# Softmax denominators by a VectorE reduction, and a reordered setup, in a fused cross-attention and mixture kernel

**Profile.** How to read it: one execution, slowest core, us unless ns; L and a number is a source line. 1 busy time by engine, 2 the same in 40 slices (tenths; PEclk the granted TensorE clock), 3 DMA queues, 4 the chain that set the end, 5 groups by cost and what they waited for, 6 DMA issues and landing times.

```text
span 1358.4 us, 28858 instructions
## 1 busy us (share of the span) xinstructions
PE 1298.7 (96%) x9996; PEld 1255.3 (92%) x9996; DVE 892.6 (66%) x1709; ACT 842.0 (62%) x1875; POOL 570.9 (42%) x489
## 2 busy tenths in 40 slices
PE   7899998899999899999979999799999999999997
PEld 5777777899999899999979999799999999999996
DVE  3556775575555567768685533277777888777884
ACT  6787776433443343444535655388888888888884
POOL 3433577247643333553442177213333333333334
PEclk9999999999999999999978999899999999999999
DMA  9332422466667867876543256367777777777774
GB/s 311 100 112 99 141 73 81 149 173 169 182 161 201 248 189 217 222 216 173 169 141 116 87 176 225 107 211 223 233 244 237 230 228 221 227 242 241 232 228 84
DMA packets 133870, 248.56 MB, mean 183 GB/s; under 512 B 18496, under 2 KB 111024, under 8 KB 119472
## 3 DMA queue, kind: packets, MB, share of 16 engines
q1 hardware_dynamic: 100752, 197.92, 43.1%
q0 software_dynamic: 32608, 49.70, 17.4%
q10 hardware_dynamic: 448, 0.17, 0.1%
HBM read 170.03 MB, written 73.52 MB: 179 GB/s over the span
## 4 chain that ended last, share of the span: by engine, by line
PE 74%; ACT 10%; POOL 6%; DMA 3%; issue 3%; DVE 2%; SPq 1%; POOLq 0%; ACTq 0%; DVEq 0%
PE bank L719 63%; ACT area L947 6%; POOL xs L1753 5%; PE bank L683 3%; PE bank L625 3%; DMA xr<-xs 1%; PE bank L760 1%; ACT area L940 1%; ACT AR L920 1%; ACT xt L927 1%; PE bank L571 1%; PE bank L615 1%; PE bank L672 1%; DMA mask<-in_mask 1%; PE bank L563 0%
## 5 line engine op out<-in xcount | busy, mean ns | idle before, releaser
L719 PE MATMUL bank<-x_h,w_h 128*128 128x256 f32 x1392 | 404.5, 291 | 1.3 <-DVE x_l L1322 0.7
L719 PE MATMUL bank<-x_h,w_l 128*128 128x256 f32 x1392 | 396.9, 285 | 0.0
L719 PE MATMUL bank<-x_l,w_h 128*128 128x256 f32 x1392 | 396.7, 285 | 0.0
L719 PE MATMUL bank<-w_h,h_h 128*128 128x256 f32 x1392 | 394.7, 284 | 0.0
L719 PE MATMUL bank<-w_l,h_h 128*128 128x256 f32 x1392 | 394.0, 283 | 0.0
L719 PE MATMUL bank<-w_h,h_l 128*128 128x256 f32 x1392 | 394.0, 283 | 0.0
L1317 DVE TENSOR_TENSOR w_l<-raw,w_h 128x1024 fp32r<-128x1024 f32 x224 | 264.9, 1237 | 18.5 <-ACT w_h L901 18.5
L719 PEld LDWEIGHTS bank<-x_h,w_h 128*128 128x128 f32 x1392 | 270.5, 194 | 1.8 <-DVE x_l L1322 1.0
L719 PEld LDWEIGHTS bank<-x_l,w_h 128*128 128x128 f32 x1392 | 270.4, 194 | 0.0
L719 PEld LDWEIGHTS bank<-x_h,w_l 128*128 128x128 f32 x1392 | 269.8, 194 | 0.0
L719 PEld LDWEIGHTS bank<-w_h,h_l 128*128 128x128 f32 x1392 | 267.3, 192 | 0.0
(11 more groups left out here) (227 smaller groups left out, 1700.7 us busy)
## 6 DMA issues: line engine op xcount, KB each, us to landing
raw<-in_W1b SPq DMA_DIRECT2D x39, 1024.0 KB
raw<-in_W2b SPq DMA_DIRECT2D x39, 1024.0 KB, 5.2
xr<-xs SPq DMA_DIRECT2D x71, 256.0 KB, 5.0
xs<-fill SPq DMA_DIRECT2D x26, 680.0 KB, 8.2
raw<-in_W1a SPq DMA_DIRECT2D x16, 1024.0 KB
raw<-in_W2a SPq DMA_DIRECT2D x16, 1024.0 KB, 5.8
b2b<-in_b SPq DMA_DIRECT2D x39, 128.0 KB, 4.5
X<-in_x SPq DMA_DIRECT2D x4, 1024.0 KB, 11.0
```

Of the source, the lines that this page charges most:

```text
L719: last = mm(dst, lhs(c, p), rhs(c, q), start=(c == 0 and n == 0), stop=(c == chunks - 1 and n == 2))
```

**Starting point.**

| what | before |
|---|---|
| median of 3 runs | 1364.41 us |
| the profiled execution, its own time | 1360.01 us |
| its span | 1358.4 us |
| granted TensorE clock, mean | 0.98 |
| PE busy (matmul) | 1298.7 us (96%) |
| DVE busy (VectorE) | 892.6 us (66%) |
| ACT busy (ScalarE) | 842.0 us (62%) |
| POOL busy (GpSimd) | 570.9 us (42%) |
| chain, by engine | PE 74%, ACT 10%, POOL 6%, DMA 3%, issue 3%, DVE 2% |
| chain, ACT area L947 (the exponentials) | 6% |
| chain, DMA mask<-in_mask | 1% |

**Task.**

```python
# x: (4, 1024, 256), ctx: (4, 77, 256), mask: (4, 77), 8 heads of 64
def _cross_attn(text, img, mask, ln_gamma, null_kv, Wq, Wkv, Wo, out_gamma):
    x = _ln(text, ln_gamma)
    q = (x @ Wq).reshape(b, n, h, dh).transpose(0, 2, 1, 3)
    k, v = jnp.split(img @ Wkv, 2, axis=-1)
    ...                                       # a null key and value ahead: 78 keys
    sim = jnp.einsum('bhid,bhjd->bhij', q * sc, k * sc)
    sim = jnp.where(m[:, None, None, :], sim, -jnp.finfo(sim.dtype).max)
    attn = jax.nn.softmax(sim, axis=-1)
    out = jnp.einsum('bhij,bhjd->bhid', attn, v)
    return _ln(out @ Wo, out_gamma)
...
attended = _cross_attn(text, img, mask, ln_gamma, null_kv, Wq, Wkv, Wo, out_gamma)
activated = jnp.tanh(attended) + text
moe_out = _moe(activated, probs, w_gate, w1, w2)      # 8 experts, top 2
x = x + jnp.tanh(moe_out + activated)
x = x + _L0_ffn_ref(_layernorm(x), ...)               # 8 experts, top 2, one shared
```

**Modification.** The exponentials no longer accumulate their sums; VectorE adds each tile's 8 heads with one reduction ahead of the reciprocal. In the setup, the mask operation moves behind the statistics of the first batch. The value product writes banks 0, 3, 4 and 5 instead of 0 to 3, so that its first two parts wait for no copy and its third waits for the copies of the first two folds; TensorE's wait for the copies of the values moves from ahead of the first scores to the first value fold.

```diff
+        KV_BANKS = ((0, 1, 2, 3), (0, 3, 4, 5))
...
             def kv_product(kv):
                 for q in range(NQ):
-                    if kv:
-                        pe.wait_ge(k_ev, q + 1)
+                    if kv and q == 2:
+                        pe.wait_ge(m_ev, 2)
                     for k in range(KC):
-                        last = mm(bank[q][:, 0:B * NCTX], ...
+                        last = mm(bank[KV_BANKS[kv][q]][:, 0:B * NCTX], ...
...
                     if n == 0:
                         pe.wait_ge(o_in_w, 16)
+                        pe.wait_ge(v_ev, NQ)
...
             kv_product(1)
             pe.wait_ge(consts, NCONST)
-            pe.wait_ge(v_ev, NQ)
             pe.wait_ge(m_ev, 4)
...
                         head = score[par][u][:, h * NK:(h + 1) * NK]
-                        last = A_(head, head, ACT.Exp, bias=smax[par][u][:, h:h + 1], accum_out=ssum[u][:, h:h + 1])
+                        last = A_(head, head, ACT.Exp, bias=smax[par][u][:, h:h + 1])
                     last.then_inc(exp_ready, 1)
...
             link(ve.memset(maskb[:], 0.0))
-            v.wait_ge(mask_in, 16)
-            link(ve.tensor_scalar(maskb[:, :, 1:NK], mask8[:].rearrange("p (b n) -> p b n", b=B), FMAX, -FMAX, ALU.mult,
-                                  ALU.add))
             v.wait_ge(q_in, 16)
...
                 def sums(u):
                     v.wait_ge(exp_ready, 2 * s - 1 + u)
+                    link(ve.tensor_reduce(ssum[u][:], score[1 - par][u][:, 0:SK].rearrange("p (h n) -> p h n", n=NK), AX.X, ALU.add))
                     if s >= 2:
                         v.wait_ge(prob_ready, 2 * s - 3 + u)
                     ve.reciprocal(srec[u][:], ssum[u][:]).then_inc(rec_ready, 1)
...
+            v.wait_ge(mask_in, 16)
+            link(ve.tensor_scalar(maskb[:, :, 1:NK], mask8[:].rearrange("p (b n) -> p b n", b=B), FMAX, -FMAX, ALU.mult,
+                                  ALU.add))
             text_shift(1, first_batch)
```

More of the change, by code:

```diff
@@ L552, in kv_product @@
                 for q in range(NQ):
-                    if kv:
-                        pe.wait_ge(k_ev, q + 1)
+                    if kv and q == 2:
+                        pe.wait_ge(m_ev, 2)
                     for k in range(KC):
-                        last = mm(bank[q][:, 0:B * NCTX], wkv[kv][:, k, q * P:(q + 1) * P], ctxT[:, k, :],
+                        last = mm(bank[KV_BANKS[kv][q]][:, 0:B * NCTX], wkv[kv][:, k, q * P:(q + 1) * P], ctxT[:, k, :],
                                   start=(k == 0), stop=(k == KC - 1))
@@ L855, in _, with of_batches @@
             act.wait_ge(kb_zero, 2)
-            def of_batches(q):
-                return bank[q][:, 0:B * NCTX].rearrange("p (b n) -> p b n", b=B)
+            def of_batches(kv, q):
+                return bank[KV_BANKS[kv][q]][:, 0:B * NCTX].rearrange("p (b n) -> p b n", b=B)
             for q in range(NQ):
@@ L864, in _ @@
                 act.wait_ge(kv_ps, q + 1)
-                A_(KB[0:DH, :, q, 1:NK], of_batches(q)[0:DH], ACT.Copy)
-                A_(KB[DH:P, :, q, NK + 1:2 * NK], of_batches(q)[DH:P], ACT.Copy).then_inc(k_ev, 1)
+                A_(KB[0:DH, :, q, 1:NK], of_batches(0, q)[0:DH], ACT.Copy)
+                A_(KB[DH:P, :, q, NK + 1:2 * NK], of_batches(0, q)[DH:P], ACT.Copy).then_inc(k_ev, 1)
             for q in range(NQ):
@@ L893, in _ @@
                 act.wait_ge(kv_ps, NQ + q + 1)
-                A_(VB[0:DH, :, q, o + 1:o + NK], of_batches(q)[0:DH], ACT.Copy)
-                A_(VB[DH:P, :, q, o + NK + 1:o + 2 * NK], of_batches(q)[DH:P], ACT.Copy).then_inc(v_ev, 1)
+                A_(VB[0:DH, :, q, o + 1:o + NK], of_batches(1, q)[0:DH], ACT.Copy)
+                A_(VB[DH:P, :, q, o + NK + 1:o + 2 * NK], of_batches(1, q)[DH:P], ACT.Copy).then_inc(v_ev, 1)
             act.wait_ge(consts, NCONST)
```

**After the run.** The kernel now needs 0.79% less time.

The changed kernel took 1354.94 us, median of 4 runs (1353.91 to 1355.67), beside 1364.7 us for the kernel before (4 runs, 1363.63 to 1366.49): a ratio of 0.9921, with a 95% interval of 0.9901 to 0.9940. That is 9.8 us less. A second series, with 4 and 7 runs, gave 1353.28 and 1364.95 us, ratio 0.9916 (0.9899 to 0.9932).

The account below looks back on a forecast made before the run. In the first 222 us nearly balanced ScalarE and TensorE alternate on the chain, with TensorE becoming the limit. Terms 6 + 1.9 + 2 - 1.5 = 8.4 us, of which 7.9 taken, gave 1356.5 us, range 1350 to 1363 us.

Parts of the forecast that it names:

- Eight exponentials shrink from 2.74 to an estimated 2.0 us a tile: ScalarE's exponentials in attention: without sums some 0.25 us each instead of 0.34, saving 0.7 us a tile, 1.4 us a step.
- TensorE becomes the limit in ordinary steps, and only its idle time is won: 6 us in ten steps: Ordinary attention steps: ScalarE's saving exceeds TensorE's idle time before the value product, so about 0.6 us a step, 6 us.
- The first steps give 2 us: First attention steps, TensorE idle about 5 us in 38.3 us: shorter exponentials give 2 us more.
- The routing steps lose 1.5 us in the first pair and nothing in the second: Routing steps from 126.1 us: VectorE's 20.82 plus 3.2 us exceeds 23.5 us, losing some 1.5 us; second pair about nothing.
- The setup gives 1.9 us: Setup: TensorE's 1.00 us wait for the value copies goes and its folds start a little earlier, 1.9 us together.
- A routing step may delay its neighbours: 0.5 us taken off: Steps beside the routing steps: possible delay, so only 7.9 us of the 8.4 us sum was taken.
- Everything behind attention only moves forward: The part after attention: bound by TensorE, so it only moves forward.
- It would end slower if VectorE's queue held up the scores in every step: All 16 attention steps: 25.6 us more, less 11.2 us ScalarE time and 1.9 us setup, 1377 us; chance of slower 0.08.

**Why the prediction was right in its sum, and where its terms were off.**

The change made the kernel 9.8 us faster in one series and 11.7 us in the other, where 7.9 us were forecast. The main cause is that ScalarE no longer sums the exponentials: with that part alone the kernel took 1354.74 us, 10.0 us less than before, against 1362.69 us, 2.0 us less, with the setup part alone. Below, the routing steps are the four attention steps (8, 9, 12 and 13 of 16) in which VectorE also chooses experts and places; the ten ordinary steps are 2 to 7, 10, 11, 14 and 15.

**Eight exponentials shrink from 2.74 to an estimated 2.0 us a tile.** They took 2.10 us, so 0.64 us were won where 0.7 us were forecast. The accumulator reads, 0.195 us each in the profile of before, overlap the next exponential, and so only 0.08 us came free with each. The Trainium skill, page "ScalarE: Activation LUTs", section "What ACT_TABLE_LOAD costs", gives about 280 ns plus 0.833 ns an element for an instruction with a bias from memory, less about 93 ns of overlap with the next; for 78 elements that is an estimate of 252 ns. The trace agrees: (2.10 - 0.35) / 7 is 0.25 us from one start to the next.

**TensorE becomes the limit in ordinary steps, and only its idle time is won: 6 us in ten steps.** The size is right: the ten steps went from 121.21 to 114.73 us, 6.5 us less. In steps 5 to 7 TensorE was busy for all of 32.84 us, and in steps 10 and 11 for all of 22.00 us. The strongest proof is the kernel with no sum at all: its VectorE does 4.4 us less in steps 5 to 7, and they take 32.83 us. The remaining ScalarE time was off the path. Steps 14 and 15 are an exception: TensorE was busy for 20.29 of their 22.51 us and still waited 2.17 us for VectorE's normalisation, as it did with the reductions taken out (2.16 us).

That only the idle time was won is too narrow. By the windows, TensorE's idle time in the ten steps fell from 7.23 to 2.68 us, and its busy time fell too, from 113.98 to 112.06 us, with as many matmuls. The end of one step shows where that comes from, first in the trace of before, then in that of after:

```profile
101.43 0.60 PE L615 MATMUL bank<-ident,AR 128*128 128x128 f32 x4
102.54 2.43 PE L683 MATMUL bank<-VW,area 128*128 128x256 f32 x10 [0.51 <-ACT area L941]
...
97.43 0.60 PE L616 MATMUL bank<-ident,AR 128*128 128x128 f32 x4
97.87 2.32 PE L684 MATMUL bank<-VW,area 128*128 128x256 f32 x10
```

In before the first group ends at 102.03 us and the value product starts at 102.54 us, 0.51 us of idle time. In after it ends at 98.03 us and the value product starts at 97.87 us, 0.16 us ahead of that end. So the wait had cost 0.67 us, and the value product behind it took 2.43 us instead of 2.32 us: together 0.8 us. The step ahead of it, which begins with such a product and ends with this wait, took 11.72 us in before and 10.95 us in after. The forecast's 0.6 us a step was too small for such steps and too large for steps 14 and 15, with 0.43 us each. That the ten add up to nearly 6 us is in part luck.

**The first steps give 2 us.** This was read off 5 us of idle time without a sum. They gave 1.94 us, from 28.16 to 26.22 us between the first mask-and-add and the value product of step 2.

**The routing steps lose 1.5 us in the first pair and nothing in the second.** The direction was right, the size of the first was over three times too large: the pairs lost 0.43 and 0.26 us at full clock. The work of VectorE was forecast as 20.82 and 3.2 us, 24.0 us in a window of 23.5 us. That explains 0.5 us of loss; the other 1.0 us had no row behind it. And the addition itself failed: in the new order of things the same window has 22.52 us, only 1.7 us more. Part of the old work was waiting inside instructions. Two lines of the timeline of before show it, GpSimd's and then VectorE's:

```profile
133.57 1.27 POOL L1747 TENSOR_TENSOR AR<-xt,AR 128x512 f32<-128x512 f32 x1 [4.70 <-ACT xt L927]
133.76 1.11 DVE L1269 TENSOR_TENSOR v<-v 128x8 f32<-128x8 f32 x1
```

The same instruction with the changed kernel, in its timeline:

```profile
128.40 0.17 DVE L1267 TENSOR_TENSOR v<-v 128x8 f32<-128x8 f32 x1
```

A VectorE instruction on 8 elements took 1.11 us and ended as GpSimd's ended; with no GpSimd instruction beside it, it took 0.17 us. Another, on 64 elements, fell from 1.27 to 0.22 us. With the reductions in the queue these two no longer fell beside GpSimd's, and that paid for part of the reductions. The reduction itself, with one input, kept its 0.79 us beside GpSimd's work. The Trainium skill, page "GPSIMD Engine Reference", section "Specifications", says that GpSimd shares its SBUF interfaces with VectorE, with contention for VectorE instructions that have two SBUF inputs; the trace agrees with it.

The reductions still cost 3.1 us in these four steps: without any sums these take 46.43 us instead of 49.55 us. Leaving the sums on ScalarE is no cheaper. With the routing steps' sums accumulated there the four steps took 47.83 us, but the steps ahead, which do part of that accumulating, took 1.6 us more, and the whole attention stage took 204.87 us against 204.99 us.

**The setup gives 1.9 us.** It was made of the 1.0 us wait for the value copies and 0.9 us for earlier folds, which had no row. Measured alone it gave 2.0 us, with an interval of 1.2 to 4.4 us. The pair of first traces seemed to deny it, as the first mask-and-add, where VectorE takes up the first scores, moved by 0.37 us only. But its start varies with the arrival of the weights. In three traces with the old setup it lay at 23.69, 24.56 and 26.02 us, mean 24.8; in five with the new one at 22.53, 22.53, 23.01, 23.32 and 23.41 us, mean 23.0. The certain part is the 1.0 us wait for the value copies, which is gone in all five. The earlier folds are not shown: the first began at 13.72, 14.38 and 14.60 us with the old setup, and at 12.45, 13.19, 13.70, 14.10 and 14.17 us with the new one. In the trace of after, the chain in the setup reads:

```profile
4.18 12.46 DMA area<-in_Wkv
16.68 4.41 PE bank L557 x16
21.10 2.10 PE bank L665 x8
```

The value product now waits for its own weights, which land at 16.6 us; in four of the five traces it does so. In one of the old traces TensorE's clock fell behind a wait of 2.75 us, which cost 1.7 us; without that the means differ by 1.2 us instead of 1.8 us. So the traces support the setup's share, but do not prove its size.

**A routing step may delay its neighbours: 0.5 us taken off.** This had no row behind it and was not needed: steps 10 and 11, behind the first routing pair, took 11.05 and 10.95 us, and steps 10, 11, 14 and 15 took the same to 0.02 us when the reductions were out. A delay of another kind came in the first trace of after. TensorE waited 1.88 us in the second routing pair, its clock then fell to 0.57 from 180 to 184 us, and the product behind it took 3.83 us, where it took 2.43 us in the other trace:

```profile
179.15 3.83 PE L684 MATMUL bank<-VW,area 128*128 128x256 f32 x10 [1.88 <-ACT area L942]
```

That pair took 26.88 us, against 25.60 us in the other trace of the same kernel, which has the same wait of 1.88 us there without a fall of the clock.

**Everything behind attention only moves forward.** In the one pair of first traces that part was 1.6 us longer after the change, but it lay between 1122.0 and 1125.6 us in eight traces whatever the kernel, and the kernel before has both ends of that range. Added up, the terms as measured are 6.5 + 1.9 - 0.7 + 1.8 = 9.5 us (8.9 us with 1.2 us for the setup), beside the 9.8 and 11.7 us of the runs. Two things stay open: the 2.0 and 10.0 us of the parts alone add to 12.0 us, and the spread of the runs does not tell that from 9.8; and what varies behind attention from one execution to the next.

**It would end slower if VectorE's queue held up the scores in every step.** It did not: taking the reductions out left steps 5 to 7 at 10.94 us each. The 11.2 us set against that loss as ScalarE time is, in the trace, TensorE's idle time ahead of the value products, of which 9.6 us was behind ScalarE; ScalarE itself was freed of 20.4 us.

**What to carry to other kernels.**

When two engines alternate on the critical path, relief for one is worth about the idle time of the other in the same stage, and not the time saved: 6.5 us were won in the ten ordinary steps from 12.8 us of ScalarE time (20 tiles of 0.64 us), where TensorE had been idle 7.2 us. A wait can cost more than the idle time that the trace shows for it: 0.51 us of idle time came with a step 0.77 us longer. Work moved to a third engine is free where its queue has room, and has to be priced in the steps where it is nearly full. Price the alternative over its neighbours too: the four routing steps were 1.7 us shorter with sums on ScalarE, and the steps ahead of them 1.6 us longer. Two single traces do not price a change of 10 us in 1360: the profiled execution can lie nearly 5 us off the median (1360.01 against 1364.7 us), so compare stage by stage, and take a second trace where stages and medians disagree.

**What the runs showed of the hardware that was not expected.**

- A VectorE instruction with two inputs in SBUF beside a GpSimd one can be held until that ends: 1.11 us instead of 0.17 us on 8 elements, 1.27 us instead of 0.22 us on 64. The time of a held instruction in a table by line is then no measure of its work, and changes when the schedule shifts. A reduction with one input kept its 0.79 us beside GpSimd's work.
- TensorE's granted clock fell to its lower level (1.2 GHz) behind short pauses, of 2.75 us in the setup and of 1.88 us in a routing pair. The length of the pause alone did not decide it. The other trace of the changed kernel has the same pause of 1.88 us at the same place, and its clock stayed up; so it did behind pauses of 1.79 and 2.23 us in the setup, and behind one of 2.60 us late in the attention stage of the kernel with no sum. These are the windows from 180 to 184 us of the first and the second trace of the changed kernel:

```profile
180.00:184.00 4.00, 4.00 (x15) 3.17 (x14) 3.69 (x12) 0.16 (x1) 2.60 (x4) 0.57 0.20 72
180.00:184.00 4.00, 4.00 (x21) 3.26 (x20) 3.69 (x12) 1.76 (x7) 2.59 (x4) 1.00 0.20 74
```

- Where the clock fell, the routing pair took 1.3 us more (26.88 against 25.60 us), and the setup from its first fold to its first scores 1.7 us more (9.18 against 7.51 us). In the last stretch of the attention stage both traces of the changed kernel show a fall, at different places, and they differ by 0.84 us there (15.33 and 14.49 us).
